# Linear attention inside a long fused kernel: a bank for each half of a batch, and another order of its steps

**Trace summary.** How to read it: one execution, slowest core, us unless ns; L and a number is a source line. 1 busy time by engine, 2 the same in 40 slices (tenths; PEclk the granted TensorE clock), 3 DMA queues, 4 the chain that set the end, 5 groups by cost and what they waited for, 6 DMA issues and landing times. The chain is left out here.

```text
span 3382.4 us, 44007 instructions
## 1 busy us (share of the span) xinstructions
PE 2989.1 (88%) x14270; PEld 1857.3 (55%) x14270; DVE 2421.7 (72%) x5355; ACT 1985.9 (59%) x3394; POOL 849.9 (25%) x947
## 2 busy tenths in 40 slices
PE   7998889898999997789888777888999998799998
PEld 5766333233777662246554333354677766677776
DVE  5665778785645777778766888867777777577776
ACT  4443667676444544544446667634577776377776
POOL 1020433422000000000002776721133332033332
PEclk8999999999999998889998889899999999799999
DMA  2000112220100330013333222223311110011111
GB/s 88 1 14 25 64 60 65 71 63 31 34 1 1 128 97 0 0 61 98 101 113 104 94 86 85 88 67 125 110 51 41 35 48 7 19 29 51 42 35 54
DMA packets 117869, 193.38 MB, mean 57 GB/s; under 512 B 18396, under 2 KB 31132, under 8 KB 117512
## 3 DMA queue, kind: packets, MB, share of 16 engines
q1 hardware_dynamic: 116056, 187.68, 17.4%
q10 hardware_dynamic: 1584, 2.88, 0.2%
HBM read 172.23 MB, written 18.25 MB: 56 GB/s over the span
## 5 line engine op out<-in xcount | busy, mean ns | idle before, releaser
L420 POOL TENSOR_TENSOR norm_rstd<-norm_rstd,minus_half 128x4 f32<-128x4 f32 (+1 forms) x136 | 176.6, 1298 | 1355.5 <-DVE norm_rstd L407 1345.3
L2516 ACT ACTIVATE main_tiles_r<-banks,feature_cols 128x512 fp32r<-128x512 f32 x512 | 353.0, 689 | 187.5 <-PE banks L262 165.8
L2524 DVE TENSOR_TENSOR main_tiles_r<-main_tiles,main_tiles_r 128x512 fp32r<-128x512 f32 x512 | 383.2, 764 | 67.8 <-ACT main_tiles L2517 66.0
L986 DVE TENSOR_REDUCE gate_scratch<-banks 128x2 f32<-128x1024 f32 (+2 forms) x320 | 344.9, 1114 | 90.2 <-PE banks L251 60.7
L1146 ACT ACTIVATE main_tiles<-banks 128x512 f32<-128x512 f32 (+1 forms) x608 | 314.5, 581 | 127.2 <-PE banks L1127 85.8
L260 PE MATMUL banks<-normed_pairs,moe_weights 128*128 128x512 f32 x740 | 368.7, 498 | 12.9 <-ACT main_tiles L2517 6.5
L2561 POOL TENSOR_TENSOR normed<-normed,main_tiles 128x512 f32<-128x512 f32 x128 | 218.0, 1703 | 532.8 <-DVE main_tiles L2550 532.8
L2517 ACT ACTIVATE main_tiles<-banks,feature_cols 128x512 f32<-128x512 f32 x512 | 350.1, 684 | 0.0
L260 PE MATMUL banks<-main_tiles_r,moe_weights 128*128 128x512 f32 x700 | 308.5, 441 | 31.9 <-DVE main_tiles_r L2524 26.8
L262 PE MATMUL banks<-normed_pairs,moe_weights 128*128 128x512 f32 x740 | 292.0, 395 | 0.0
L261 PE MATMUL banks<-normed_pairs,moe_weights 128*128 128x512 f32 x740 | 291.7, 394 | 0.0
(11 more groups left out here) (376 smaller groups left out, 6672.2 us busy)
## 6 DMA issues: line engine op xcount, KB each, us to landing
main_tiles<-gates_d SPq DMA_DIRECT2D x400, 256.0 KB, 3.3
mamba_tiles<-c_rows_d SPq DMA_DIRECT2D x92, 256.0 KB, 3.4
spare_nat<-c_rows_d SPq DMA_DIRECT2D x36, 256.0 KB, 3.3
found_d<-main_tiles SPq DMA_DIRECT2D x32, 256.0 KB, 2.0
parts_d<-bf_parts SPq DMA_DIRECT2D x48, 128.0 KB, 1.8
q_stacks<-parts_d SPq DMA_DIRECT2D x192, 32.0 KB
k_stacks<-parts_d SPq DMA_DIRECT2D x192, 32.0 KB
weight_staging<-in_w SPq DMA_DIRECT2D x22, 256.0 KB, 3.8
```

The costliest lines, as they stand in the source:

```text
L420: eng.tensor_tensor(rstd[:, k, 1, 0:w], rstd[:, k, 0, 0:w], minus_half[:, 0:w], ALU.pow).then_inc(s.norm_pow)
L986: eng.tensor_reduce(o.rearrange("p (n s) -> p s n", s=2)[:, :, j0:j0 + per], psum[:, b0:b0 + 2, 0:per * (k1 - k0)].rearrange("p s (n c) -> ...
L2516: eng.activation(pair_3(j)[0], psum[:, 2 + j % 2, :], ACT.Relu, bias=bias)
L2524: eng.tensor_tensor(lo, h3_of(j), hi.bitcast(F32), ALU.subtract).then_inc(s.m3_lo)
```

**Starting point.**

- median of 3 executions: 3385.81 us (3383.91 to 3388.94)
- profiled execution, its own time: 3384.11 us
- profiled execution, span: 3382.4 us
- TensorE busy (PE): 2989.1 us, 88% of the span
- VectorE busy (DVE): 2421.7 us, 72%
- ScalarE busy (ACT): 1985.9 us, 59%
- mean granted TensorE clock: 0.957 of full

**Computes.**

```python
q = split_heads(x @ Wq.T)                      # 16 heads of 8
k = split_heads(x @ Wk.T)
v = split_heads(x @ Wv.T)
q = elu(q) + 1.0
k = elu(k) + 1.0
kv_state = einsum('bhnd,bhne->bhde', k, v)     # one state for a whole batch
k_state = k.sum(axis=2)
attn_out = einsum('bhnd,bhde->bhne', q, kv_state)
denom = maximum(einsum('bhnd,bhd->bhn', q, k_state), 1e-06)
attn_out = attn_out / denom
# plus a convolution over three tokens of x, then the projection Wp and the bias bp
```

**Patch.** Half 0 gets a bank of its own for sums, turn and output: bank 3, which the values `v` use in the first part of a batch, and bank 6 in the last batch, since the mixture of experts takes bank 3 there. The order becomes both halves' sums, both divisions, both turns, both additions, both projections. In exchange the next batch's `v0` waits for `x0` of this batch. The planned period of a batch goes from 24 to 22, the norms of a batch are planned 3 (half 0) and 2 (half 1) sooner against its start and their steps are spread by a factor of 1.5, and the following mixture of experts is planned 4 sooner against the last batch.

```diff
@@ -2576,12 +2576,12 @@
 
 
 
-    LA_US = 24.0
+    LA_US = 22.0
     T_LA = m3_at[-1] + M3_CHUNK + 1.0
     la_at = [T_LA + LA_US * b for b in range(NB)]
-    LA_PE = numbered("k0 v0 q0 kv0 k1 v1 q1 kv1 n0 t0 p0 n1 t1 p1")
+    LA_PE = numbered("k0 v0 q0 kv0 k1 v1 q1 kv1 n0 n1 t0 t1 p0 p1")
     LA_ACT = numbered("kr0 ke0 vc0 qr0 qe0 c0 kr1 ke1 vc1 qr1 qe1 c1")
-    LA_DVE = numbered("kp0 qp0 a0 a1 a2 kp1 qp1 b0 b1 b2 mk mk2 dm0 dr0 r0 s0 x0 dm1 dr1 r1 s1 x1")
+    LA_DVE = numbered("kp0 qp0 a0 a1 a2 kp1 qp1 b0 b1 b2 mk mk2 dm0 dr0 r0 dm1 dr1 r1 s0 x0 s1 x1")
 
     def la_pe(b, name):
         return (s.la_pe0, s.la_pe1)[b % 2], len(LA_PE) * (b // 2) + LA_PE[name]
@@ -2613,14 +2613,19 @@
     def la_den(half):
         return psum[:, 4, 256 + 64 * half:320 + 64 * half]
 
+    def la_out(b, half):
+
+
+        return psum[:, 5 if half else 3 if b < NB - 1 else 6, :]
+
     heads_16 = heads[:, 0:P:HD]
 
     for b in range(NB):
         for half in range(2):
             c = 2 * b + half
-            norms.append(Norm(la_at[b] - 26.0 + 9.0 * half, ("la", c), lambda c=c: chunk(c), x_ready[c], None,
+            norms.append(Norm(la_at[b] - 29.0 + 10.0 * half, ("la", c), lambda c=c: chunk(c), x_ready[c], None,
                               lambda b=b, half=half: la_tile(b, f"x{half}"),
-                              (lambda b=b: la_dve(b - 2, "x1")) if b >= 2 else (lambda: (s.m2_z2, 144)), None, None))
+                              (lambda b=b: la_dve(b - 2, "x1")) if b >= 2 else (lambda: (s.m2_z2, 144)), None, None, 1.5))
             x_ready[c] = lambda b=b, half=half: la_dve(b, f"x{half}")
 
     def pool_la_ones(eng):
@@ -2651,7 +2656,7 @@
                 if half:
                     eng.wait_ge(*la_act(b, "vc0"))
                 elif b:
-                    eng.wait_ge(*la_act(b - 1, "vc1"))
+                    eng.wait_ge(*la_dve(b - 1, "x0"))
                 for t in range(TPC):
                     z = eng.matmul(psum[:, 3, t * TILE:(t + 1) * TILE], x[:, t * TILE:(t + 1) * TILE],
                                    w3n[:, N3["v"]:N3["v"] + P], start=True, stop=True)
@@ -2676,29 +2681,32 @@
                                    start=half == 0 and t == 0, stop=half == 1 and t == TPC - 1)
                 z.then_inc(la_pe(b, "kv0")[0])
             for half in range(2):
-                q, rows_ = la_tile(b, f"q{half}"), la_tile(b, f"k{half}")
-                begin = t0 + 14.2 + 8.3 * half
-                yield begin
-                if half:
-                    eng.wait_ge(*la_dve(b, "x0"))
+                q = la_tile(b, f"q{half}")
+                yield t0 + 14.2 + 2.0 * half
+                if half == 0:
+                    eng.wait_ge(*la_dve(b, "mk2"))
+                    eng.wait_ge(*la_act(b, "vc1"))
                 else:
-                    eng.wait_ge(*la_dve(b, "mk2"))
+                    eng.wait_ge(*la_dve(b, "dm0"))
                     if b:
                         eng.wait_ge(*la_dve(b - 1, "x1"))
                 for t in range(TPC):
                     sl = slice(t * TILE, (t + 1) * TILE)
                     eng.matmul(la_den(half)[:, NH * t:NH * (t + 1)], q[:, sl], la_state(b, P, P + NH), start=True, stop=True)
-                    z = eng.matmul(psum[:, 5, sl], q[:, sl], la_state(b, 0, P), start=True, stop=True)
+                    z = eng.matmul(la_out(b, half)[:, sl], q[:, sl], la_state(b, 0, P), start=True, stop=True)
                 z.then_inc(la_pe(b, "n0")[0])
-                yield begin + 3.8
+            for half in range(2):
+                rows_ = la_tile(b, f"k{half}")
+                yield t0 + 18.2 + 1.8 * half
                 eng.wait_ge(*la_dve(b, f"r{half}"))
                 for t in range(TPC):
                     sl = slice(t * TILE, (t + 1) * TILE)
-                    z = eng.transpose(psum[:, 5, sl], rows_[:, sl], ident)
+                    z = eng.transpose(la_out(b, half)[:, sl], rows_[:, sl], ident)
                 z.then_inc(la_pe(b, "t0")[0])
-                yield begin + 6.3
+            for half in range(2):
+                yield t0 + 20.7 + 1.8 * half
                 eng.wait_ge(*la_dve(b, f"s{half}"))
-                eng.matmul(psum[:, 5, :], w3n[:, N3["p"]:N3["p"] + P], la_tile(b, f"l{half}"), start=True,
+                eng.matmul(la_out(b, half), w3n[:, N3["p"]:N3["p"] + P], la_tile(b, f"l{half}"), start=True,
                            stop=True).then_inc(la_pe(b, "p0")[0])
 
     def act_la(eng, batches):
@@ -2754,24 +2762,25 @@
             eng.tensor_tensor(la_state(b, 0, P), psum[:, 4, 0:P], heads, ALU.mult).then_inc(done)
             eng.tensor_scalar(la_state(b, P, P + NH), heads_16, psum[:, 4, P:P + 1], None, ALU.mult).then_inc(done)
             for half in range(2):
-                rows_, loc, rec = la_tile(b, f"k{half}"), la_tile(b, f"l{half}"), la_rec(b, half)
-                begin = la_at[b] + 14.2 + 8.3 * half
-                yield begin + 1.4
+                rows_, rec = la_tile(b, f"k{half}"), la_rec(b, half)
+                yield la_at[b] + 15.6 + 1.8 * half
                 eng.wait_ge(*la_pe(b, f"n{half}"))
                 eng.tensor_scalar(rec, la_den(half), 1e-6, None, ALU.max).then_inc(done)
                 eng.wait_ge(*la_dve(b, f"dm{half}"))
                 eng.reciprocal(rec, rec).then_inc(done)
                 eng.wait_ge(*la_dve(b, f"dr{half}"))
                 eng.tensor_tensor(rows_.rearrange("p (n d) -> p n d", d=HD),
-                                  psum[:, 5, :].rearrange("p (n d) -> p n d", d=HD),
+                                  la_out(b, half).rearrange("p (n d) -> p n d", d=HD),
                                   rec[:, :, None].broadcast_to([P, 64, HD]), ALU.mult).then_inc(done)
-                yield begin + 5.0
+            for half in range(2):
+                loc = la_tile(b, f"l{half}")
+                yield la_at[b] + 19.4 + 2.2 * half
                 eng.wait_ge(*la_pe(b, f"t{half}"))
-                eng.tensor_tensor(loc, psum[:, 5, :], loc, ALU.add).then_inc(done)
-                yield begin + 7.4
+                eng.tensor_tensor(loc, la_out(b, half), loc, ALU.add).then_inc(done)
+                yield la_at[b] + 21.5 + 2.2 * half
+                xs = chunk(2 * b + half)
                 eng.wait_ge(*la_pe(b, f"p{half}"))
-                xs = chunk(2 * b + half)
-                eng.scalar_tensor_tensor(out=xs, in0=psum[:, 5, :], scalar=col("bp"), in1=xs, op0=ALU.add,
+                eng.scalar_tensor_tensor(out=xs, in0=la_out(b, half), scalar=col("bp"), in1=xs, op0=ALU.add,
                                          op1=ALU.add).then_inc(done)
 
     def la_parts(part):
@@ -2782,7 +2791,7 @@
     on_act += la_parts(act_la)
     on_dve += la_parts(dve_la)
     on_pool.append(pool_la_ones)
-    plan_moe3(la_at[-1] + 20.0)
+    plan_moe3(la_at[-1] + 16.0)
 
     norms.sort(key=lambda m: m.at)
     norm_no.update({m.key: n for n, m in enumerate(norms)})
```

**Outcome.** The kernel needs nearly the same time, 0.35% less.

The kernel after takes 3376.56 us in the median of 10 executions (3373.49 to 3383.87) against 3389.28 us for the kernel before on the same chips: the ratio is 0.9965, with a 95% interval of 0.9956 to 0.9973; further down, the range behind each ratio is such an interval. The profiled execution took 3374.5 us by its own time, with a span of 3372.8 us; TensorE is busy 2981.9 us, VectorE 2420.3, ScalarE 1985.7, and the mean granted clock is 0.961.

The account below looks back on a forecast made before the run. No engine was taken as full; a TensorE and VectorE chain on the path bounds the stage. Back 0.5, front about 2, clock 0.5 to 1 us: four batches at 3 us give 12 us, so 3374 us, range 3364 to 3386.

Parts of the forecast that it names:

- the path: The linear attention, a TensorE and VectorE chain, lies on it: the next mixture is full and starts only behind it.
- The sum behind it: Per batch, 2.5 us from back and front plus 0.5 to 1 us from the clock; four batches at 3 us give 12.
- The term that was mis-sized: In the batches, shorter holes let the low clock cover less of sums, turns and projections: 0.5 to 1 us a batch.
- The sum for the order: From first sums to next k0, the new order's steps add to 13.3 us against 13.8, only 0.5 less.
- The front: From k0 to the sums: loses a turn (about 0.4) and most of a wait near 1.39 us, about 2 us.
- Four equal batches: In the linear attention, four batches gain 3 us each, 12 us together.
- The way to the other side: v0 waits for x0; second half's wait, turn, projection no longer hidden: 1.5 us a batch beyond gains, 3392 us; slower 0.08.

**Why the prediction was right, and where its terms were off.**

The forecast was 12 us less, 3374 us, counted from the 3386 us of the kernel before in its first executions; the kernel fell by 12.7 us, from 3389.28 to 3376.56 us. The direction, the path and the size of the total hold. The sum behind it holds only in part. In what follows the front of a batch goes from its first matmul (k0) to its first sums, and the back from there to the next batch's k0.

- **The main cause is TensorE's clock, with shorter waits beside it.** Each batch has holes in which TensorE waits for VectorE; behind them the granted clock falls from 2.4 to 1.2 GHz, and the sums, turns and projections then run at half speed. With the change the granted clock rises from 0.79, 0.73 and 0.71 to 0.84, 0.78 and 0.80 in the first three batches. Of the 12.8 us that these batches lost, 6.3 are the same matmuls of their backs in less time; 4.4 lie in the fronts, and 2.1 are the rest of the backs. That the clock has such a price was shown by giving the old kernel, in its holes, matmuls whose result nobody reads: the clock became 0.94, 1.00 and 0.98, and the kernel took 3373.79 us against 3390.45 (ratio 0.9952, 0.9936 to 0.9967), about as large a gain as the change's without any of it. Over a stretch that holds the four batches, the end of the mixture ahead of them and the start of the one behind, the filling took 13.2 us off the old kernel and 4.8 off the new one, where the clock fell again in one batch all the same. So the clock's part of the 12.8 us that this stretch lost is at most about 8.4 by this difference, and about half by the matmuls' durations; the exact share is not shown.
- **The term that was mis-sized** is the clock: the prediction put it at 0.5 to 1 us a batch. In the second batch, the sums, turn, projection and norm transposes of the back, the same matmuls, took 2.3 us less, and in its neighbours 2.0 us; the first sums alone went from 3.78 to 2.04 us in the second batch. The clock's whole price is larger still: the new order's back took 13.4 us in a batch at the lower clock and 8.1 us in one without it.
- **The sum for the order was about right, at one clock.** It gave 13.3 us for the back of a batch, against 13.8 before, because the second half's sums cover the first half's division but its own division and turn come into the open. The second batch's back lost 3.0 us, and without the 2.3 us of the shorter matmuls that is 0.7, where the sum had 0.5. With the norms planned as before, a back that ran at the lower clock took 13.4 us. At the full clock the old order took 9.0 us and the new one 8.0 to 8.1. So in the back the order by itself is worth 0.4 to 1 us a batch.
- **The front** was put at 2 us less, and it lost 2.1 us in the second batch, 1.0 and 1.3 in its neighbours. TensorE's waits in the second batch's front went from 4.75 to 2.95 us: two waits for norms are gone, one of them as forecast, but the one right ahead of the sums grew from 1.39 to 1.99. The norms' new plan does part of this, but alone it leaves the time at a ratio of 0.9992 (0.9981 to 1.0003).
- **A loss was not foreseen**: the earlier norms put their VectorE passes ahead of the subtraction that feeds the mixture of experts in front of the stage. TensorE stops there twice for 1.5 us, and the stage begins 2.5 us later. The old order with the new norms loses 2.9 us there; the new order with the old norms still loses 1.4, because a norm's statistics still stand ahead of one of the subtractions there (TensorE waits 0.65 and 1.05 us); that the shorter planned period of a batch put them there is not tested by itself.
- **Four equal batches** were assumed. Three gave 3.8, 5.2 and 3.9 us; the last gave 2.4, where matmuls of the next mixture stood between its steps before, too. The larger gain of the three, the smaller one of the last and the loss in front come out near 12 us together, so the total was hit in part by luck, by terms that are off in opposite directions.
- **The way to the other side** was that the next v0 waits for the first half's residual, and that the second half's wait, turn and projection are no longer hidden in the next batch's front. It was real, but small: in the second batch the wait ahead of the second turn is 0.78 us, while 1.63 us ahead of the first turn went away. The second projection still runs behind the next k0, and v0 follows it without a wait.

The Trainium skill, in "TensorE: Matmul & The Clock Gate", Part 1, says of the clock gate that "the default state is throttled, and activity releases the throttle". The traces agree: added matmuls raised the granted clock of the second batch from 0.73 to 1.00 and shortened it from 29.9 to 24.5 us.

What stays open is which hole tips the clock. Behind the same hole of 1.99 us ahead of the second batch's sums it fell in the kernel after, and stayed up in one with the same order of steps up to the end of this batch (the last mixture of experts planned 4 later), where the batch took 22.7 us instead of 24.8. So a single batch's gain, read from one trace, is not the order's alone. The shorter planned period of a batch, 22 in place of 24, was not tried by itself.

**What to carry to other kernels.**

Where the granted clock of a stretch is well under 1.00, price a change of order twice, with the matmuls' durations at either clock, and ask whether it closes holes; here the lower clock cost the old order 13.2 us in three batches. A few idle matmuls in the holes are the test for this, and here they were worth about as much as the whole change. A step that is moved earlier takes its engine's time from whatever stood there: look there for what the move costs.

**What the runs showed of the hardware that was not expected.**

The same eight sums took 3.78 us at the lower clock and 1.89 us at the full one, a factor of 2.0, while they were counted as busy in both. And more work made the stage faster: ten idle matmuls in each of three batches, 1.46 us for three of them, took 16.7 us off the kernel. No long pause was needed for the clock to fall: in the second batch of the kernel after it fell within the first sums, where the longest hole of the batch until then was 1.99 us, and in the third batch of the new kernel with its holes filled where it was 1.64 us. TensorE worked on both sides of these holes.
